# A feed-forward tower's gated stage: the last of three products a chunk moves to GpSimd, two up tiles move to PSUM

## What was changed

The last unit's product (unit 2) is formed by GpSimd, one chunk later, from int32 inputs to an int32 result; VectorE keeps the products of units 0 and 1, and all three maxima. ScalarE writes the integer ups of units 0 and 1 to PSUM as int32; the gates alternate between two PSUM tiles instead of three. The order of the instructions within a chunk is written out anew on every engine, semaphores are counted per unit, and the stores and loads of SyncE are issued in the order in which their data come. GpSimd's wait for hd_gated remains only ahead of unit 1's integer sigmoid and ahead of the product. In the down stage ScalarE converts a chunk in two instructions, one for the f32 part and one for the int32 part.

```diff
--- before.py
+++ after.py
@@ -38,6 +38,8 @@
 KEPT = 8
+MADE = 2
+TAKEN = UNITS - 1
...
-        self.prod = tensor("prod_scratch", [NC, UNITS, P, UW])
+        self.prod = tensor("prod_scratch", [NC, UNITS, P, UW], I32)
...
-            for u in range(UNITS):
+            for u in range(MADE):
                 pe.wait_ge(up_out, UNITS * (NC - 1) + u + 1)
                 split_products(pe, ps[u], w.ffn[0], xhi, xlo, 0, u).then_inc(w.gate_mm_done, 1)
...
-        gated = sb("hd_gated", [P, UNITS, UW], I16)
+        gated_two = sb("hd_gated", [P, TAKEN, UW], I16)
+        gated_last = sb("hd_gated_last", [P, UW], I32)
+        gated = [gated_two[:, 0, :], gated_two[:, 1, :], gated_last[:, :]]
         up_last = sb("hd_up_last", [P, UW])
         up = [w.bridge[:, 0, :], w.bridge[:, 1, :], up_last[:, :]]
-        upq = sb("hd_upq", [P, UNITS, UW], I16)
-        prod = sb("hd_prod", [P, UNITS, UW])
+        upq_last = sb("hd_upq_last", [P, UW], I32)
+        prod = sb("hd_prod", [P, UNITS, UW], I32)
         unit_max = sb("hd_unit_max", [P, UNITS * NC])
         one_max = sb("hd_one_max", [P, 1])
-        ps = w.unit_ps
         ps_search = ctx.enter_context(nc.psum_tensor("ps_search", [P, UW], F32))
+        gate_ps = w.unit_ps[0:MADE]
+        upq = [w.unit_ps[MADE][:, :].bitcast(I32), ps_search[:, :].bitcast(I32), upq_last[:, :]]
...
+        def slot(m, u):
+            return (m.s2 + u) % 2
+
         def product(c, u):
-            return kept(w, c, u) if isinstance(c, int) and c >= SENT else prod[:, u, :]
+            at = kept(w, c, u) if isinstance(c, int) and c >= SENT else prod[:, u, :]
+            return at if u == TAKEN else at.bitcast(F32)
...
+            def load(l, u):
+                if l and not (isinstance(l.c, int) and l.c == 0 and u < 2):
+                    wait(sp, upq_done[u], l.c)
+                    sp.dma_start(up[u], dram.up[l.c, u]).then_inc(up_in[u], 16)
+
+            def store(x, u):
+                if x and not (isinstance(x.c, int) and x.c >= SENT):
+                    sp.wait_ge(prod_done[u], x.c + 1)
+                    sp.dma_start(dram.prod[x.c, u], prod[:, u, :]).then_inc(stored[u], 16)
+
+            def step(l, m, s):
+                load(l, 0)
+                load(l, 1)
+                store(m, 0)
+                store(s, TAKEN)
+                store(m, 1)
+                load(l, TAKEN)
+
+            run_steps(sp, step, (0, 1, 2), UNROLL, FIRST, LAST)
...
+                if m:
                     for u in range(UNITS):
-                        wait(pe, gate_done, UNITS * (m.c - 1) + u + 1)
-                        split_products(pe, ps[u], w.ffn[0], xhi, xlo, m.c, u).then_inc(mm_done, 1)
+                        if not (isinstance(m.c, int) and m.c == 0 and u < MADE):
+                            pe.wait_ge(gate_done, UNITS * m.c + u + 1 - MADE)
+                            split_products(pe, gate_ps[slot(m, u)], w.ffn[0], xhi, xlo, m.c, u).then_inc(mm_done, 1)
...
+            def up_ints(x, u):
+                act.wait_ge(up_in[u], 16 * (x.c + 1))
+                wait(act, prod_done[u], x.c)
+                act.activation(upq[u], up[u], ACT.Copy, scale=w.factor[:, U_INV:U_INV + 1]).then_inc(upq_done[u], 1)
+
             def step(m, s):
+                if m and not first(m, 0):
+                    gate_and_sigmoid(m, 0)
+                if s:
+                    up_ints(s, TAKEN)
                 if m:
-                    for u in range(UNITS):
-                        if not first(m, u):
-                            gate_and_sigmoid(m, u)
-                        act.wait_ge(up_in[u], 16 * (m.c + 1))
-                        wait(act, prod_done, UNITS * (m.c - 1) + u + 1)
-                        act.activation(upq[:, u, :], up[u], ACT.Copy, scale=w.factor[:, U_INV:U_INV + 1])\
-                           .then_inc(upq_done, 1)
+                    up_ints(m, 0)
+                    gate_and_sigmoid(m, 1)
+                    up_ints(m, 1)
+                    gate_and_sigmoid(m, TAKEN)
...
         @block.gpsimd
         def _(pool):
+            def sigmoid_int(m, u):
+                pool.wait_ge(sig_done, UNITS * m.c + u + 1)
+                if u == 1:
+                    pool.wait_ge(gated_done[0], m.c + 1)
+                pool.sem_inc(pool_turn, 1)
+                pool.tensor_scalar(sigq[:, u, :], sig[:, u, :], 65536.0, 1.0, ALU.mult, ALU.mult).then_inc(sigq_done, 1)
+
+            def last_product(s):
+                pool.wait_ge(gated_done[TAKEN], s.c + 1)
+                pool.wait_ge(upq_done[TAKEN], s.c + 1)
+                if not (isinstance(s.c, int) and s.c >= SENT):
+                    wait(pool, stored[TAKEN], 16 * s.c)
+                wait(pool, unit_done[TAKEN], s.c)
+                pool.tensor_tensor(product(s.c, TAKEN), gated[TAKEN], upq[TAKEN], ALU.mult).then_inc(prod_done[TAKEN], 1)
+
             def step(m, s):
                 if m:
                     for u in range(UNITS):
-                        pool.wait_ge(sig_done, UNITS * m.c + u + 1)
-                        wait(pool, gated_done, UNITS * m.c + u)
-                        pool.sem_inc(pool_turn, 1)
-                        pool.tensor_scalar(sigq[:, u, :], sig[:, u, :], 65536.0, 1.0, ALU.mult, ALU.mult)\
-                            .then_inc(sigq_done, 1)
+                        sigmoid_int(m, u)
+                    pool.wait_ge(gated_done[1], m.c + 1)
+                if s:
+                    last_product(s)
...
+            def gate_times_sigmoid(m, u):
+                dve.wait_ge(sigq_done, UNITS * m.c + u + 1)
+                wait(dve, prod_done[u], m.c)
+                dve.scalar_tensor_tensor(out=gated[u], in0=sigq[:, u, :], scalar=w.factor[:, A_INV:A_INV + 1],
+                                         in1=gate[:, u, :], op0=ALU.mult, op1=ALU.mult).then_inc(gated_done[u], 1)
+
+            def times_up(m, u):
+                dve.wait_ge(gated_done[u], m.c + 1)
+                dve.wait_ge(upq_done[u], m.c + 1)
+                if not (isinstance(m.c, int) and m.c >= SENT):
+                    wait(dve, stored[u], 16 * m.c)
+                wait(dve, unit_done[u], m.c)
+                dve.tensor_tensor(product(m.c, u), gated[u], upq[u], ALU.mult).then_inc(prod_done[u], 1)
 
             def step(m, s):
-                for u in range(UNITS):
-                    if m:
-                        dve.wait_ge(sigq_done, UNITS * m.c + u + 1)
-                        wait(dve, prod_done, UNITS * (m.c - 1) + u + 1)
-                        dve.scalar_tensor_tensor(out=gated[:, u, :], in0=sigq[:, u, :],
-                                                 scalar=w.factor[:, A_INV:A_INV + 1], in1=gate[:, u, :],
-                                                 op0=ALU.mult, op1=ALU.mult).then_inc(gated_done, 1)
-                    if u > 0 and m:
-                        find_largest(m.c, u - 1)
-                    if u == 0 and s:
-                        find_largest(s.c, UNITS - 1)
-                    if m:
-                        dve.wait_ge(gated_done, UNITS * m.c + u + 1)
-                        dve.wait_ge(upq_done, UNITS * m.c + u + 1)
-                        if not (isinstance(m.c, int) and m.c >= SENT):
-                            wait(dve, stored[u], 16 * m.c)
-                        wait(dve, unit_done, UNITS * (m.c - 1) + u + 1)
-                        dve.tensor_tensor(product(m.c, u), gated[:, u, :], upq[:, u, :], ALU.mult)\
-                           .then_inc(prod_done, 1)
+                if m:
+                    gate_times_sigmoid(m, 0)
+                if s:
+                    find_largest(s.c, 1)
+                if m:
+                    times_up(m, 0)
+                    gate_times_sigmoid(m, 1)
+                    find_largest(m.c, 0)
+                    times_up(m, 1)
+                if s:
+                    find_largest(s.c, TAKEN)
+                if m:
+                    gate_times_sigmoid(m, TAKEN)
...
-                    act.activation(oint[:, q.s2, :], src, ACT.Copy, scale=w.factor[:, O_INV:O_INV + 1])\
-                       .then_inc(int_done, 1)
+                    act.activation(oint[:, q.s2, 0:TAKEN * UW], src[:, 0:TAKEN * UW].bitcast(F32), ACT.Copy,
+                                   scale=w.factor[:, O_INV:O_INV + 1]).then_inc(int_done, 1)
+                    act.activation(oint[:, q.s2, TAKEN * UW:UNITS * UW], src[:, TAKEN * UW:UNITS * UW],
+                                   ACT.Copy, scale=w.factor[:, O_INV:O_INV + 1]).then_inc(int_done, 1)
...
-        w.ints = sb(ctx, "x_parts", [P, 2, XHALF])
+        w.ints = sb(ctx, "x_parts", [P, 2, XHALF], I32)
```

More of the change, by code:

```diff
@@ L1103, in kept, with kept_all @@
     return w.ints[:, r % 2, at:at + UW]
+def kept_all(w, p):
+    return w.ints[:, p % 2, (p // 2) * UNITS * UW:(p // 2 + 1) * UNITS * UW]
 def loaded(w, slot):
@@ L1135, in hidden @@
         mm_done, gate_done, sig_done = w.gate_mm_done, sem("hd_gate_done"), sem("hd_sig_done")
```

(69 more changed lines are left out.)

## The computation

```python
def ref(...):                       # the gated feed-forward layer, h is [16384, 256]
    x = act_qdq(x)                  # round to 16 bits by the largest |x| of the whole tensor
    up = act_qdq(x @ lpbq_dequant(w_up).T)          # [16384, 768]
    gate = act_qdq(x @ lpbq_dequant(w_gate).T)      # [16384, 768]
    sig = fixed_qdq_u16(jax.nn.sigmoid(gate))       # clip(round(s * 65536), 0, 65535) / 65536
    gate = act_qdq(gate * sig)
    o = act_qdq(gate * up)
    return o @ lpbq_dequant(w_down).T
```

## The kernel as it stood

| | |
|---|---|
| median of 3 runs | 1695.64 us (1695.27 to 1696.23) |
| the profiled execution | 1695.35 us, span 1693.6 us |
| busy over the span: PE, DVE, ACT, POOL | 88%, 81%, 61%, 30% |
| gated stage, products of VectorE | the first starts at 1081.5 us, the last at 1414.68 us |
| gated stage, pace | hd_gated of successive units starts at 1206.44 and 1209.93 us, 3.49 us apart |
| DMA in the gated stage, stored chunks | about 300 GB/s |

### Profiler output for the unedited kernel

One profiled execution on the slowest core, in us unless ns is written; L12 is line 12 of the kernel. 1 busy time (PEld: TensorE's weight loads), 2 busy tenths in 40 slices (PEclk: granted clock), 3 DMA queues, 4 the chain that ended last, 5 costly groups with the idle time before them and its releaser, 6 DMA issues. The chain is left out here.

```text
span 1693.6 us, 26388 instructions
## 1 busy us (share of the span) xinstructions
PE 1488.4 (88%) x8153; PEld 894.4 (53%) x8182; DVE 1369.8 (81%) x2123; ACT 1029.8 (61%) x1922; POOL 504.2 (30%) x332
## 2 busy tenths in 40 slices
PE   3699999999986799999999999887777883999998
PEld 1466666666665344444444444333333332888887
DVE  7899999999997777777777777799999996554444
ACT  5589999999996432222222222699999993333332
POOL 2588888888874000000000000122222331000000
PEclk9899999999998799999999999999999996999999
DMA  4023223233222233333333333488888743478886
GB/s 155 28 103 115 102 99 110 107 114 107 103 92 99 100 128 132 137 148 124 124 149 136 124 136 148 175 300 301 302 300 300 258 149 119 135 267 304 323 315 236
DMA packets 100441, 283.87 MB, mean 168 GB/s; under 512 B 18207, under 2 KB 36134, under 8 KB 100262
## 3 DMA queue, kind: packets, MB, share of 16 engines
q1 hardware_dynamic: 76462, 247.98, 40.7%
q0 software_dynamic: 6144, 16.79, 3.3%
q10 hardware_dynamic: 17784, 18.49, 3.2%
HBM read 143.90 MB, written 139.30 MB: 167 GB/s over the span
## 5 line engine op out<-in xcount | busy, mean ns | idle before, releaser
L902 PE MATMUL unit_ps<-x_parts,ffn 128*128 (+1 forms) x1152 | 438.5, 381 | 67.4 <-ACT hd_gate L1211 63.5
L903 PE MATMUL unit_ps<-x_parts,ffn 128*128 (+1 forms) x1152 | 437.5, 380 | 0.0
L904 PE MATMUL unit_ps<-x_parts,ffn 128*128 (+1 forms) x1152 | 437.4, 380 | 0.0
L1242 POOL TENSOR_SCALAR hd_sigq<-hd_sig 128x1024 uint16<-128x1024 f32 x96 | 100.3, 1044 | 768.6 <-ACT hd_sig L1215 546.0
L978 ACT ACTIVATE gu_up<-unit_ps 128x1024 f32<-128x1024 f32 x96 | 98.3, 1024 | 358.2 <-PE unit_ps L904 358.2
L902 PEld LDWEIGHTS unit_ps<-x_parts,ffn 128*128 128x128 f16 x1152 | 112.7, 98 | 238.3 <-ACT hd_gate L1211 84.0
L1381 PE MATMUL dn_ps<-down_weights,dn_hi 128*128 128x256 f16 x768 | 210.9, 275 | 13.0 <-DVE dn_lo L1396 12.8
L1382 PE MATMUL dn_ps<-down_weights,dn_hi 128*128 128x256 f16 x768 | 210.7, 274 | 0.0
L1383 PE MATMUL dn_ps<-down_weights,dn_lo 128*128 128x256 f16 x768 | 210.7, 274 | 0.0
L1359 ACT ACTIVATE dn_int<-x_parts,factor 128x3072 int16<-128x3072 f32 x32 | 91.3, 2855 | 180.0 <-DMA x_parts<-prod_scratch 61.0
L904 PEld LDWEIGHTS unit_ps<-x_parts,ffn 128*128 128x128 f16 x1152 | 112.9, 98 | 134.3 <-issue 1.1
(11 more groups left out here) (188 smaller groups left out, 2883.1 us busy)
## 6 DMA issues: line engine op xcount, KB each, us to landing
up_scratch<-gu_up SPq DMA_DIRECT2D x96, 512.0 KB, 2.6
prod_scratch<-hd_prod SPq DMA_DIRECT2D x72, 512.0 KB, 3.5
x_parts<-prod_scratch SPq DMA_DIRECT2D x24, 1536.0 KB, 8.9
bridge<-up_scratch SPq DMA_DIRECT2D x64, 512.0 KB, 4.8
h_scratch<-h SPq DMA_DIRECT2D x32, 512.0 KB, 2.6
x2t_scratch<-x2t SPq DMA_DIRECT2D x32, 512.0 KB, 2.7
bridge<-x2t_scratch SPq DMA_DIRECT2D x32, 512.0 KB, 3.9
hd_up_last<-up_scratch SPq DMA_DIRECT2D x32, 512.0 KB, 4.8
```

Source lines behind the costliest of these rows:

```text
L902: pe.matmul(ps[:, i * CH:(i + 1) * CH], wa, hi, start=(h == 0), stop=False)
L903: pe.matmul(ps[:, i * CH:(i + 1) * CH], wa, lo, start=False, stop=False)
L904: mm = pe.matmul(ps[:, i * CH:(i + 1) * CH], wb, hi, start=False, stop=(h == KH - 1))
```

## On the chip

New time over old: 1.0185, so slower.

The changed kernel takes 1726.84 us (median of 5 runs, 1724.36 to 1734.48) against 1695.91 us before, a ratio of 1.0185 with a 95% interval of 1.0168 to 1.0202: 31 us slower. The profiled execution has a span of 1722.5 us against 1693.6 us, 28.9 us more. The stages are read from the traces of the profiled executions, so they add up to the second difference and not to that of the medians.

The account below looks back on a forecast made before the run. VectorE bounds the gated stage before; after, ScalarE, DMA and a GpSimd ring lie close by. 24 x 0.5 + 8 x 0.75 = 18 us gained, about 2 given back: 1695.6 - 16 = 1680 us, between 1667 and 1700.

Parts of the forecast that it names:

- The bound before, and what the move removes: Gated stage: VectorE is the bound at 10.47 us a chunk; removing one of nine instructions leaves 9.3 us.
- GpSimd's int32 product at 2.4 us: Gated stage: GpSimd's int32 product was taken as 2.4 us, plus 0.3 us of handing over.
- where the product starts: Gated stage: GpSimd's product starts when the second gated integers are done; VectorE then waits some 0.4 us for its result.
- a ring only through VectorE of 9.7 us: Gated stage: six VectorE instructions (7.0 us) plus GpSimd's product and handing over (2.7 us) make 9.7 us a chunk.
- a sum of nine instructions, 9.7 us: Gated stage: ScalarE keeps nine instructions, 3.22 us a unit and 9.7 us a chunk where nothing holds them up.
- 10.0 and 9.7: Gated stage: expected us a chunk, 10.0 for the 24 stored chunks and 9.7 for the 8 kept.
- ups near a saturated DMA: Gated stage: DMA engines need about 9.2 us of a 10.47 us chunk; near saturation ScalarE waits for some ups.
- 18 had been forecast: Gated stage: total gain of 18 us, as 24 x 0.5 + 8 x 0.75.
- The way to the other side: Gated stage: a product of 3.4 us or more makes the ring 10.7 us, kernel near 1704 us; slower had chance 0.16.
- What is given back: Filling, the last product on GpSimd and the down stage's split conversion give back about 2 us.

## Looking back

### Why the prediction was wrong

The prediction had 1680 us, between 1667 and 1700; the kernel took 1726.8 us, where it had taken 1695.9.

The main cause: the new kernel is 31 us slower because a ring of waits between ScalarE and GpSimd sets 11.3 us a chunk (11.39 in the turn that was read closely) where VectorE's work had set 10.47. The gated stage, of 32 chunks, took 26.7 us longer by it; the split conversion adds some 3 us in the down stage. GpSimd's product releases the single buffer of the last unit's up integers; ScalarE, held at that instruction, then works through seven instructions in order; GpSimd needs the last of them before its next product. With a second buffer for that up, so that its load and not ScalarE waits for the product, the kernel took 1685.6 us (0.9936 of the 1697.4 us that the kernel before took beside it), and the gated stage 325.6 us against 365.8. With one buffer, those integers formed later in ScalarE's order and their load issued ahead of the stores, it took 1686.2 us.

- **The bound before, and what the move removes.** The prediction said that VectorE was full, that one of its nine instructions goes, and that 9.3 us are left. That was right: in a window of the stored chunks VectorE's busy time fell from 50.00 to 41.46 us of 50, which at 11.32 us a chunk is 9.4, and with the product put back on VectorE and all else of the change kept, it was full again and the kernel took 1696.7 us, the time before.
- **GpSimd's int32 product at 2.4 us.** Right: it took 2.35 us. In the change only a short part of it had VectorE's product beside it (0.41 us in the turn read), but with two buffers it took 2.36 us with a whole product of VectorE, one operand in PSUM, beside it. VectorE's own product took 1.21 us, so GpSimd's int32 one was 1.94 times as long. The Trainium skill, "GPSIMD Engine Reference", section 3.1, has 1.96 for an f32 add of 2048 elements a partition, twice the length; the rows here agree.
- **The step that failed: where the product starts.** The prediction had it start as soon as the second gated integers are done, with a ring only through VectorE of 9.7 us. In the change they were done at 1217.90 us (a start at 1216.62 and 1.28 us) and the product started at 1219.74. In front of it stood GpSimd's integers of the last sigmoid, which waited for ScalarE. The prediction counted ScalarE as a sum of nine instructions, 9.7 us, as if it ran ahead freely; it overlooked that the last unit's up integers have one buffer, which the product of the chunk before must release first, and that this instruction stands at the head of seven. This left out a ring of 11.39 us and missed the sign of the outcome. With two buffers the product did start as predicted, 0.24 us after the second gated integers (1244.67 us, after 1243.02 and 1.41 us).
- **The sizes without that ring.** With two buffers the pace, from the first to the last of VectorE's second products, was 10.06 us over the stored chunks ((1315.0 - 1103.7) / 21) and 9.73 over the kept ones ((1392.9 - 1324.8) / 7). The prediction had 10.0 and 9.7; the kernel at hand ran at 11.32 us ((1343.5 - 1105.8) / 21). Over the kept chunks the reason was right too: ScalarE was busy for 39.61 of 40 us, as the sum of its nine instructions says. Over the stored ones the 10.0 was in part luck: the prediction let ScalarE wait for ups near a saturated DMA, and those waits were 0.7 us in all between 1100 and 1390 us. What makes a stored chunk 0.3 us longer than a kept one stays open. Nor did the whole gain come: the gated stage was 13.5 us shorter than before (339.1 to 325.6) where 18 had been forecast, and the kernel was 11.8 us faster in the medians where the forecast was 16.
- **The way to the other side.** The prediction saw the danger in a product of 3.4 us, at 1704 us. The product was not slow, and the kernel was slower still than that. The danger was in the order.
- **What is given back.** About 2 us were allowed for filling, the last product on GpSimd and the split conversion in the down stage. That was too little: the down stage alone took 3.5 us longer, and in four kernels with the split it was some 3 us longer on average than in the two without.

Two lesser causes were ruled out. VectorE idled 1.9 to 2.1 us a chunk ahead of the maximum of GpSimd's product, but between 1100 and 1390 us that wait fell from 45.8 to 12.7 us in total when a second buffer freed ScalarE, with the product as long as before. TensorE's granted clock was 0.93 to 0.97 in the windows of the stored chunks after, 1.00 before, between its levels of 1.2 and 2.4 GHz; it fell behind waits of TensorE for ScalarE's gates (70.3 us between 1100 and 1390 us): after one of 2.82 us matmuls took up to 0.63 us each in place of 0.38. ScalarE waited for TensorE 0.4 us in all, and with two buffers, the same gate tiles and more work in the same time the clock was 0.97 to 1.00, so the loss does not come from there.

### What to carry to other kernels

When work moves to another engine, follow each buffer that it reads back to the engine that refills it, and ask what stands behind that refill in the same in-order engine or queue. The sum of an engine's instructions gives its pace only if none of them waits for a late consumer: here one wait at the head of seven instructions cost 40 us of the stage, and one load behind two stores, of which the first waits for that consumer, cost 82. When all engines show gaps and the pace is slower, add up one turn of the mutual waits. Here a second buffer, or the refill placed later with its load ahead of the stores, gave the same 1686 us.

### What the runs showed of the hardware that was not expected

GpSimd and VectorE stretched each other even in operations that were undisturbed in the kernel before, where between 1100 and 1400 us hd_gated took at most 1.275 us and the integer sigmoid at most 1.045. In the run with two buffers GpSimd's integer sigmoid sometimes began just ahead of VectorE's hd_gated, which reads two SBUF tiles, and VectorE took 1.94 us in place of 1.28:

```profile
1212.29 1.05 POOL L1277 TENSOR_SCALAR hd_sigq<-hd_sig 128x1024 uint16<-128x1024 f32 x1 [0.76 <-ACT hd_sig L1242]
...
1212.47 1.94 DVE L1323 SCALAR_TENSOR_TENSOR hd_gated<-hd_sigq,factor,hd_gate 128x1024 int16<-128x1024 uint16 x1
```

With the product back on VectorE, from two SBUF tiles, it was GpSimd that gave way, and its integer sigmoid took 1.75 us:

```profile
1204.16 1.25 DVE L1318 TENSOR_TENSOR hd_prod<-hd_gated_last,hd_upq_last 128x1024 f32<-128x1024 int32 x1
...
1204.57 1.75 POOL L1274 TENSOR_SCALAR hd_sigq<-hd_sig 128x1024 uint16<-128x1024 f32 x1 [0.23 <-ACT hd_sig L1241]
```

In both pairs the one that began first kept its time, and the other took longer, by 0.66 and 0.71 us. The Trainium skill, "GPSIMD Engine Reference", section 8, says that GpSimd shares its SBUF interfaces with VectorE and that contention comes, among others, with VectorE instructions of two SBUF inputs. These rows agree. In the change itself hd_gated stayed between 1.275 and 1.284 us and the integer sigmoids between 1.037 and 1.057 us from 1100 to 1400 us, so this has no part in its loss.

ScalarE took 1.10 us to write the up integers to PSUM as int32, and 1.15 us to write them to SBUF; VectorE's product took 1.21 us with one operand in PSUM and 1.24 us, in the kernel before, with both int16 tiles in SBUF.
